# Layer 0 of an edge-softmax GNN kernel: three stages over the edges rewritten as one pass with a running maximum by blocks

### What does this kernel compute?

```python
# layer 0
feats = concatenate([edges, nodes[senders], nodes[receivers]])
h = relu(feats @ msg_w1 + msg_b1)                 # 256 wide
msgs = (h @ msg_w2 + msg_b2) @ msg_w3 + msg_b3
g = relu(msgs @ ag_w1 + ag_b1) @ ag_w2 + ag_b2
gate = (g @ ag_w3 + ag_b3)[:, 0]
w = exp(gate - segment_max(gate, receivers)[receivers])
attn = w / segment_sum(w, receivers)[receivers]
aggr = segment_sum(attn[:, None] * msgs, receivers)
out = ((relu(concatenate([nodes, aggr]) @ up_w1 + up_b1)) @ up_w2 + up_b2) @ up_w3 + up_b3
```

### What does the change do?

`edge_scores`, `softmax_weights` and `aggregate` are replaced by one stage, `message_layer`. The gathered sums stay in SBUF (24 pairs deep), so `payload_dram` goes. After every 8 pairs the block's 16 x 128 scores are turned to rows, scanned forward and backward for the maximum of each destination up to here, with the running value carried to the next block; the tile's sum so far is shrunk by the exponential of the drop, and the messages are weighed and added to one accumulator. The one-hot of the sum is made on ScalarE from a distance and a Relu. The gate's scores are made for two pairs at once from one PSUM bank, where there were two. In the plan's stage the attributes' three distinct bf16 parts are turned on TensorE, copied from PSUM by ScalarE and written three, two and one times to `attr_dram`, now 96 rows by edges, which the pass loads as it is. What only the plan needs is freed before the layer. `message_layer` has no counterpart line by line; its core and that of the new turn are these (what is left out of it are semaphores, small tiles and the stages `turn_edges`, `turn_carries` and `scan_rows`, which carry the maximum across the block as in `edge_layer`):

```diff
-STACK_BLOCKS = 8
+STACK_BLOCKS = 10
+TURN = 8
...
-            v.tensor_scalar(c.chunk_at[:], chunk[0:1, :], float(P * STACK), None, ALU.mult)
+            v.tensor_scalar(c.chunk_at[:], chunk[0:1, :], float(P), None, ALU.mult)
...
         @block.tensor
         def _(pe):
+            for n in range(2):
+                stack_turn(pe, n)
             pe.wait_ge(s_counted, TILES - 1)
             nc.tensor.matmul(ps_count[:], c.ones[:], count[:], start=True, stop=True).then_inc(s_total, 1)
+            for n in range(2, 4):
+                stack_turn(pe, n)
             pe.wait_ge(s_picked, KB)
...
+            for n in range(4, STACK_BLOCKS):
+                stack_turn(pe, n)
...
+def message_layer(nc, c, name, table):
...
+    Q = HM
+    F = HM + 1
+    R = BLOCK
+    RING = 3
...
+        got = st.sb("got", [P, BODY, 2, F])
...
+        p_dst = [st.ps(f"dst{i}", [P, 2 * Q]) for i in range(2)]
+        p_hid = [st.ps(f"hid{i}", [P, 4 * P]) for i in range(2)]
+        p_gate = st.ps("gate", [P, 4 * P])
+        p_sum = [st.ps(f"sum{i}", [P, 4 * P]) for i in range(2)]
+        p_row = st.ps("row", [P, 4 * P])
...
+                for j in range(2):
+                    sp.dma_start(attr_t[:, k % PAIRS, j * P:(j + 1) * P],
+                                 c.attr_dram[:, bass.ds(chunk[k % 2 * 2 + j], P)]).then_inc(s_attr[k % PAIRS], 16)
...
+            def pick(it, k):
+                q, n = it * BODY + k, k % PAIRS
+                if k % 2 == 0:
+                    tile[:] = load_four(nc, PE, c.tile_at[3 * Q], 2 * q, (TILES - 1) * 3 * Q)
+                pe.wait_ge(s_hot, q + 1)
+                need(pe, s_pre, q - 1)
+                pe.wait_ge(s_attr[n], 32 * (3 * it + k // PAIRS) + 32)
+                for j in range(2):
+                    to = p_dst[k % 2][:, j * Q:(j + 1) * Q]
+                    parts = table_flat[:, bass.ds(tile[k % 2 * 2 + j], 3 * Q)]
+                    nc.tensor.matmul(to, attr_t[:, n, j * P:(j + 1) * P], c.w_stack[:], start=True, stop=False)
+                    for part in range(3):
+                        last = nc.tensor.matmul(to, hot[:, n, j * P:(j + 1) * P], parts[:, part * Q:(part + 1) * Q],
+                                                start=False, stop=(part == 2))
+                last.then_inc(s_dst, 1)
...
+            def gate_hidden(it, k, q):
+                need(pe, s_score, q)
+                nc.tensor.matmul(p_gate[:], c.ones_bf[0:3, :], c.bg_parts[:].rearrange("n a d -> n (a d)"),
+                                 start=True, stop=False, skip_group_check=True)
+                pe.wait_ge(s_hid_t, it * BODY + k + 1)
...
+                    for j in range(2):
+                        for f in range(2):
+                            last = nc.tensor.matmul(p_gate[:, (i * 2 + j) * P:(i * 2 + j + 1) * P],
+                                                    hid_t[:, (k - 1 + i) % 3, f, j * P:(j + 1) * P], c.wg[:, f, :],
+                                                    start=False, stop=(f == 1), skip_group_check=True)
+                last.then_inc(s_gmm, 1)
+
+            def turn_scores(it, slot, b):
+                pe.wait_ge(s_block, b + 1)
+                need(pe, s_weight, b)
+                pe.sem_inc(s_held, 1)
+                nc.tensor.transpose(p_row[0:R, 0:P], score[:, slot, :], c.ident[:]).then_inc(s_turned, 1)
...
+            def turn_weights(it, slot, b):
+                pe.wait_ge(s_drop, b * 2 + 2)
+                pe.wait_ge(s_scan, b * 3 + 3)
+                pe.sem_inc(s_held, 1)
+                nc.tensor.matmul(p_row[:, COL_DROP:COL_DROP + 1], first_hot[:], drops[:], start=True, stop=True)
+                pe.wait_ge(s_exp, b + 1)
+                pe.sem_inc(s_held, 1)
+                nc.tensor.transpose(p_row[:, COL_WEIGHT:COL_WEIGHT + R], weight_row[:], c.ident[0:R, 0:R]
+                                    ).then_inc(s_back, 1)
+
+            def add(it, k):
+                q = it * BODY + k
+                if k % 2 == 0:
+                    pe.wait_ge(s_sum_hot, quad(it, k) + 1)
+                pe.wait_ge(s_weighed, q + 1)
+                need(pe, s_sum, 2 * q)
+                for j in range(2):
+                    at = k % 2 * 2 + j
+                    last = nc.tensor.matmul(p_sum[j][:, 0:F], sum_hot[:, k // 2 % 4, at * P:(at + 1) * P],
+                                            got[:, k, j, :], start=True, stop=True)
+                last.then_inc(s_mm, 1)
+
+            skewed(pe, [(5, at_block(turn_scores)), (8, at_block(turn_weights)), (0, pick), (2, turn_hidden),
+                        (6, at_block(turn_carries)), (3, at_quad(gate_hidden)), (17, add),
+                        (5, at_block(turn_edges))], 17, BODY)
+
...
+            def keep_weights(it, slot, b):
+                act.wait_ge(s_back, b + 1)
+                need(act, s_shrunk, b - 2)
+                nc.scalar.activation(shrink[:, slot, :], p_row[:, COL_DROP:COL_DROP + 1], ACT.Exp)
+                nc.scalar.copy(weight[:, slot, :], p_row[:, COL_WEIGHT:COL_WEIGHT + R]).then_inc(s_weight, 1)
+
+            def distances(it, k, q):
+                s = k // 2 % 2
+                need(act, s_sum_hot, q - 1)
+                for at in range(4):
+                    ins = nc.scalar.activation(away[:, s, at * P:(at + 1) * P], c.node_row[:], ACT.Abs,
+                                               bias=c.neg_local[:, bass.ds(4 * q + at, 1)])
+                ins.then_inc(s_away, 1)
+
+            def one_hot(it, k, q):
+                act.wait_ge(s_away, q + 1)
+                need(act, s_mm, 2 * q - 6)
+                nc.scalar.activation(sum_hot[:, k // 2 % 4, :], away[:, k // 2 % 2, :], ACT.Relu,
+                                     bias=c.ones[:, 0:1], scale=-1.0).then_inc(s_sum_hot, 1)
+
+            def weigh(it, k):
+                slot = k // BLOCK_PAIRS
+                act.wait_ge(s_weight, it * RING + slot + 1)
+                for j in range(2):
+                    at = k % BLOCK_PAIRS * 2 + j
+                    ins = nc.scalar.activation(got[:, k, j, :], got[:, k, j, :], ACT.Relu,
+                                               scale=weight[:, slot, at:at + 1])
+                ins.then_inc(s_weighed, 1)
+
+            skewed(act, [(0, indices), (7 + 8, at_block(exponent)), (8 + 8, at_block(keep_weights)),
+                         (2 + 8, relu_hidden), (16 + 6, at_quad(distances)), (16 + 7, at_quad(one_hot)),
+                         (16 + 8, weigh)], 24, BODY)
...
+            def gate_scores(it, k, q):
+                slot, first = k // BLOCK_PAIRS, k // 2 % 4 * 4
+                dve.wait_ge(s_gmm, q + 1)
+                need(dve, s_score, q)
+                if k % BLOCK_PAIRS == 1:
+                    need(dve, s_turned, it * RING + slot - 2)
+                for j in range(4):
+                    ins = v.scalar_tensor_tensor(p_gate[:, j * P:(j + 1) * P], p_gate[:, j * P:(j + 1) * P], 0.0,
+                                                 c.gate_w[:], ALU.max, ALU.mult,
+                                                 accum_out=score[:, slot, first + j:first + j + 1])
+                ins.then_inc(s_score, 1)
+                if k % BLOCK_PAIRS == BLOCK_PAIRS - 1:
+                    dve.wait_ge(s_score, q + 1)
+                    v.tensor_scalar(score[:, slot, :], score[:, slot, :], c.gate_b[:], None, ALU.add).then_inc(s_block, 1)
+
+            def scan_steps(it, slot, b):
+                dve.wait_ge(s_turned, b + 1)
+                dve.wait_ge(s_masks[slot], 48 * it + 48)
+                scan(fwd[:], masks[:, slot, 0:P], p_row[0:R, 0:P], cols[:, (slot - 1) % RING, 2:3], ALU.add,
+                     ALU.max).then_inc(s_scan, 1)
+                scan(bwd[:, rev], masks[:, slot, P:2 * P][:, rev], p_row[0:R, 0:P][:, rev], -BIG, ALU.add,
+                     ALU.max).then_inc(s_scan, 1)
...
+            def running_top(it, slot, b):
+                opened = cols[:, (slot - 1) % RING, 2:3]
+                dve.wait_ge(s_cols, b + 1)
+                need(dve, s_exp, b)
+                v.tensor_copy(cols[:, slot, :], p_row[0:R, COLS:COLS + 3]).then_inc(s_col, 1)
+                dve.wait_ge(s_col, b + 1)
...
+            def accumulate(it, k, j):
+                q = it * BODY + k
+                if k % 2 == 0 and j == 0:
+                    tile[:] = load_four(nc, DVE, c.tile_at[F], 2 * q, (TILES - 1) * F)
+                to = sums[:, bass.ds(tile[k % 2 * 2 + j], F)]
+                if k % BLOCK_PAIRS == 0 and j == 0:
+                    slot, b = k // BLOCK_PAIRS, it * RING + k // BLOCK_PAIRS
+                    need(dve, s_sum, 2 * q)
+                    v.tensor_tensor(to, to, shrink[:, slot, :].to_broadcast([P, F]), ALU.mult).then_inc(s_shrunk, 1)
+                    dve.wait_ge(s_shrunk, b + 1)
+                dve.wait_ge(s_mm, q + 1)
+                need(dve, s_sum, 2 * q + j)
+                v.tensor_tensor(to, to, p_sum[j][:, 0:F], ALU.add).then_inc(s_sum, 1)
+
```

(92 more changed lines are left out.)

536 lines of the change are left out of this document (161 added, 375 removed).

### Where does the old version spend its time?

One profiled execution on the slowest core, in us unless ns is written; L12 is line 12 of the kernel. 1 busy time (PEld: TensorE's weight loads), 2 busy tenths in 40 slices (PEclk: granted clock), 3 DMA queues, 4 the chain that ended last, 5 costly groups with the idle time before them and its releaser, 6 DMA issues. The chain is left out here.

```text
span 2404.3 us, 55569 instructions
## 1 busy us (share of the span) xinstructions
PE 1754.1 (73%) x11122; PEld 1420.1 (59%) x11123; DVE 1522.0 (63%) x4702; ACT 952.1 (40%) x2663; POOL 1281.1 (53%) x1385
## 2 busy tenths in 40 slices
PE   1106999999999599987756666677765676777773
PEld 1002888888888377766245555566633565666662
DVE  3715455555555699942657777777755777777675
ACT  0223333333333388833334334344433434334342
POOL 1321777777777000010177777777615777777770
PEclk9558999999999799999756787755566656555555
DMA  2222999999999388810155555555304444444441
GB/s 67 117 117 80 257 271 265 270 266 267 273 269 270 113 265 263 265 36 0 60 168 145 145 143 145 142 144 144 104 29 126 132 132 133 131 129 132 132 124 43
DMA packets 272133, 379.49 MB, mean 158 GB/s; under 512 B 101813, under 2 KB 171913, under 8 KB 270921
## 3 DMA queue, kind: packets, MB, share of 16 engines
q0 software_dynamic: 59904, 165.79, 25.7%
q1 hardware_dynamic: 180191, 146.56, 22.6%
q10 hardware_dynamic: 31929, 65.99, 7.3%
HBM read 287.34 MB, written 90.74 MB: 157 GB/s over the span
## 5 line engine op out<-in xcount | busy, mean ns | idle before, releaser
L1252 POOL DMA_INDIRECT edge_got<-gather_dram,edge_index x832 | 806.8, 970 | 290.8 <-issue 222.8
L1315 PE MATMUL edge_sum<-edge_got,edge_sum_hot 128*128 128x136 f32 (+1 forms) x1664 | 451.3, 420 | 245.5 <-DVE edge_got L1434 194.2
L1315 PEld LDWEIGHTS edge_sum<-edge_got,edge_sum_hot 128*128 128x128 f32 x1664 | 360.5, 298 | 288.8 <-issue 272.0
L1016 POOL DMA_INDIRECT score_got<-gather_dram,score_index x416 | 394.1, 947 | 170.6 <-issue 103.5
L1273 PE MATMUL edge_dst<-sums_table,edge_pick_hot 128*128 x2496 | 337.2, 291 | 81.9 <-DVE edge_prod L1376 61.6
L1273 PEld LDWEIGHTS edge_dst<-sums_table,edge_pick_hot 128*128 128x128 bf16 x2496 | 275.2, 133 | 133.0 <-issue 100.2
L1124 DVE TENSOR_TENSOR score_got<-score_dst,score_got 128x512 f32<-128x512 f32 x208 | 144.0, 692 | 261.7 <-PE score_dst L1049 249.0
L1376 DVE TENSOR_TENSOR edge_prod<-edge_dst,edge_got 128x512 f32<-128x512 f32 x208 | 143.6, 690 | 236.0 <-DMA edge_got<-gather_dram,edge_index 217.9
L1346 ACT ACTIVATE edge_away<-keep_node_row,keep_neg_local 128x128 f32<-128x128 f32 x832 | 265.1, 390 | 0.0
L1333 ACT ACTIVATE edge_weight_row<-edge_diff 128x128 f32<-128x128 f32 (+1 forms) x52 | 16.1, 309 | 581.1 <-DVE edge_diff L1423 581.1
L1075 PE MATMUL score_gate<-first_wg,score_hid_t 128*128 128x128 f32 x1664 | 236.9, 285 | 0.7 <-ACT score_hid_t L1097 0.7
(11 more groups left out here) (339 smaller groups left out, 2719.5 us busy)
## 6 DMA issues: line engine op xcount, KB each, us to landing
payload_dram<-score_got ACTq DMA_DIRECT2D x208, 257.0 KB
agg_pay<-payload_dram SPq DMA_DIRECT2D x208, 257.0 KB
edge_pick_hot<-hot_dram SPq DMA_DIRECT2D x208, 128.0 KB
score_local<-local_dram SPq DMA_DIRECT2D x104, 128.0 KB
hot_dram<-score_hot SPq DMA_DIRECT2D x104, 128.0 KB
edge_got<-gather_dram,edge_index POOLq DMA_INDIRECT x832
score_attr<-attr_dram SPq DMA_DIRECT2D x416, 24.0 KB
attr_dram<-stack_parts ACTq DMA_DIRECT2D x8, 1171.9 KB
```

Of the source, the lines that this page charges most:

```text
L1016: nc.gpsimd.indirect_dma_start(got[:, k, j, :], None, c.gather_dram[layer][:, :], bass.IndirectOffsetOnAxis(ap=index[:, k // 2, k % 2 * 2 ...
L1252: nc.gpsimd.indirect_dma_start(got[:, k, j, :], None, c.gather_dram[layer][:, :], bass.IndirectOffsetOnAxis(ap=index[:, k // 2 % 6, at:at ...
L1315: last = nc.tensor.matmul(p_sum[k % 4][:, j * F:(j + 1) * F], sum_hot[:, k // 2 % 4, at * P:(at + 1) * P], got[:, k, j, D:W], start=True, ...
```

### How long did it take before?

| what | value |
|---|---|
| median of 3 runs | 2402.76 us (2401.49 to 2410.77) |
| profiled execution, its own time | 2406.22 us |
| its span in the profile | 2404.3 us |
| PE busy (TensorE matmul) | 1754.1 us, 73% |
| DVE busy (VectorE) | 1522.0 us, 63% |
| POOL busy (GpSimd) | 1281.1 us, 53% |
| ACT busy (ScalarE) | 952.1 us, 40% |
| DMA moved | 379.49 MB |

### Did it help?

Run time went up by 11.0%.

| kernel | median us | range | ratio to the kernel before, 95% |
|---|---|---|---|
| before | 2402.12 (4 runs) | 2396.44 to 2410.77 | |
| changed | 2668.14 (4 runs) | 2659.29 to 2672.56 | 1.1099 [1.1055, 1.1144] |

The change costs 266 us. The profiled execution of the changed kernel took 2659.29 us, with a span of 2657.5 us; it is the shortest of its four, so the differences of the traces add up to 253 us.

What follows compares the result with a forecast made beforehand. PE's matmuls were taken to bound layer 0: 740 us, plus 25 for ends, 42 for waits and 5 for new turns, gave 812 against 801 us, 11 us slower. Forecast 2412 us, range 2362 to 2475 us.

Steps and rivals of the forecast that it cites:

- the attributes' new turns in the plan's stage: Before layer 0: passing through PSUM and ScalarE and waiting on the plan's matmuls adds 5 us.
- TensorE's floor: One pass of layer 0: PE's own matmuls take 3.56 us a pair, or 740 us for 208 pairs.
- the attributes' turns: Layer 0's scores: PE no longer turns attributes there, about 0.15 us a pair less than 2.64 us.
- the block's small turns: One pass of layer 0: PE's small turns for each block add an estimated 0.1 us a pair.
- The waits and the ends: One pass of layer 0: waits lose about 0.2 us a pair, 42 us; the ends add 25 us.
- clearing, filling and draining: Ends of the one pass: clearing the accumulator, filling and a drain of 17 pairs add 25 us.
- sums that must be free one pair on: One pass: a tie between the engines, one of the reasons given for losing about 0.2 us a pair, 42 us.
- three engines loaded at 80 to 97%: One pass: PE, ScalarE (2.9 us a pair) and VectorE (near 3) so loaded should lose about 0.2 us a pair.
- the drain at ScalarE's pace: End of the one pass: 17 pairs drain at ScalarE's pace, within 25 us that also cover clearing and filling.
- The prediction said that the payload's way out and back did not bound TensorE: Layer 0's scores: the removed payload traffic did not bound PE, busy 548.1 of 548.4 us with DMA at 0.96.

### Why was the prediction wrong?

**The main cause: one copy in the plan's stage.** The change came out at 2668.1 us in place of 2402.1 us, 266 us slower, for the most part because the plan's stage before layer 0 became 187 us longer; layer 0's edges, now one pass, took 73 us more. ScalarE copies the attributes that TensorE turned out of PSUM, fifty times 1000 bf16 values on 48 partitions, and writes consecutive values 80 bytes apart in SBUF. Each copy took 4.78 us. With the same copy walking in runs of 8 values (16 bytes), every value landing where it did, it took 0.985 us, and the kernel 2520.5 us: 148 of the 266 us. Written with no gaps at all it took 0.984 us, so 16-byte runs lose nothing, and neither reading bf16 from PSUM nor reading it 256 bytes apart was what made the copy slow. The Trainium skill, "Advanced Engine Details and Errata", section "Memory Cachelines", says that SBUF has lines of 16 bytes and that an access that goes to another line each time pays a penalty. The runs agree in that writes in runs of 16 bytes cost nothing extra; the penalty here was 3.8 us per 1000 bf16 writes on ScalarE, each 80 bytes from the one before.

**The step that failed.** The prediction gave the attributes' new turns in the plan's stage 5 us, as something that passes through PSUM and ScalarE and waits on the plan's matmuls. It never priced the copy or its DMAs by a row. The stage became 187 us longer, and three terms were in that: the strided writes, 148 us; the issue of three DMAs a block on ScalarE's own queue, 4.7 to 5.5 us between its casts and copies, which was worth 32 us when SyncE issued them (the projection started at 194.6 instead of 229.1 us); and a rest of 5 us, by which the projection then still started later than in the kernel before. Even the copy at its fast rate, with the rows of before as a guide (the Relu's 597 ns for 512 values, so an estimated 1.2 us for 1000), would have made fifty copies of some 58 us on a chain that ran from 74 to 156 us before. With the attributes' part alone in the old three stages the kernel took 2578.9 us, 178 us more than before: the same cause without the one pass. (The forecast names 2412 us, where its own sum, 2403 and 11, gives 2414; that changes nothing.)

**TensorE's floor came out near, partly by luck.** The prediction put TensorE's own work in the pass at 3.56 us a pair: 2.64 us of the old score stage, less 0.15 for the attributes' turns, plus 0.97 for the sums and 0.1 for the block's small turns. PE was busy 704.0 of 772 us at 3.935 us a pair, which is 3.59 us. But the 0.15 is not borne out: without the attributes' turns the old score stage took 541.2 in place of 548.2 us, 0.03 us a pair. Something else must have come out lower than the sum has it, and the runs don't say what, since matmuls overlap. The small turns' own records add up to 0.2 us a pair, and with the banks of the sums handed over one by one PE was busy only 3.48 us a pair, less than the 2.60 and 0.97 us of the stages it replaces.

**The waits and the ends were too small.** The prediction gave 0.2 us a pair or 42 us for waits, and 25 us for clearing, filling and draining. It counted from the first pair's turn of hidden values to the node update, which took 801 us before; in the changed kernel it took 870 us. Of these, 0.35 us a pair or 72 us are waits, and 52 us are what 208 pairs at 3.935 us leave, nearly all of it the drain. It named two reasons for the waits. The one, sums that must be free one pair on, was right: of 68 us that PE was idle in the steady part, 52 came before the sums' matmuls, nearly all until VectorE had emptied the banks. With VectorE's two additions of a pair side by side, the kernel took 13.6 us less; with each of the two sum banks also handed over on its own, another 56.7 us less, and layer 0's edges then took 811 us, against 809 us of the old three stages. The other reason, three engines loaded at 80 to 97%, was read too high: VectorE had 2.39 us a pair, not 3, and ScalarE 2.30, not 2.9, which is 61 and 59% of the time (some 3% of the records are missing). The prediction had multiplied mean durations by counts where the instructions overlap: the 832 distances of the attention layers, 390 ns each, are busy for 265.1 us and not 324.

**The drain.** The prediction had the drain at ScalarE's pace. In the changed kernel each pair of it was the sums' matmuls, then two additions, then the next, 3.4 us a pair. The matmuls took 2.05 us there, at a granted clock of 0.50, and 1.03 us in the steady part. With the banks handed over one by one the clock over the drain was 0.86 in place of 0.58, and 57 us fell to 36 us. So in these traces the wait costs twice: the clock fell to TensorE's lower level of 1.2 GHz, half of the full one, after the engine had stood idle 1.3 and 2.1 us before the sums of two pairs, waiting for the banks.

**What the saved traffic was worth.** The prediction said that the payload's way out and back did not bound TensorE. The share of the DMA engines fell from 0.96 in the old score stage to 0.43 in the pass, and 108 MB less were moved (379.5 to 271.6 MB), and the time did not follow: at its best here, one pass is as long as three stages, since TensorE does nearly the same matmuls in it.

**What stays open.** Writes by SyncE and the handover by banks were not run together; the two savings act in stages that follow each other, and their sum would give an estimated 2507.0 - 32.2 - 56.7 = 2418 us, still above before, where 2507.0 us is the kernel with 16-byte runs and the two additions side by side. How much of the 56.7 us is the wait itself and how much the clock was not separated. Whether DMA or TensorE held the old score stage at 2.60 us a pair was not tried.

### What carries over to other kernels?

Price every new operation of a side stage by a row, its strides included: when a copy must scatter 2-byte values, let the loop that is contiguous in the target be innermost, if only for 16 bytes, and let the source be the strided one, as PSUM was here. Count the issue time of a DMA on the queue of the engine that issues it, above all where that engine's chain sets the stage's end. When a pair of PSUM banks is passed between two engines, give each bank its own semaphore; waiting for both at both ends cost 57 us of 2507 us here. And add up busy times, not mean durations times counts, when you ask how loaded an engine will be.

### What did the runs show of the hardware?

- A ScalarE copy of 48 x 1000 bf16 from PSUM to SBUF: 4.78 us with writes 80 bytes apart, 0.985 us in runs of 16 bytes with reads 256 bytes apart, 0.984 us dense.
- Three DMAs from ScalarE's queue, from 16 partitions each, with 3, 2 and 1 copies of 5000 bf16 values, held the issuing queue for 4.7 to 5.5 us; the longest single issue was 4.6 us, the median 0.44 us.
- A GpSimd subtraction of 125 x 640 f32 takes 1.39 us, and took 10.4 us once, in the kernel with 16-byte runs, where VectorE was running its 24 operations of the plan, each with two inputs in SBUF:

```profile
99.41 13.59 DVE L440 SCALAR_TENSOR_TENSOR plan_tile_half<-early_step_row,plan_turn,plan_tile_half 128x416 f32<-128x416 f32 x24
...
103.84 10.41 POOL L1778 TENSOR_TENSOR stack_rest<-stack_x,stack_parts 125x640 f32<-125x640 f32 x1 [9.48 <-ACT stack_parts L1801]
...
113.03 1.67 DVE L442 TENSOR_TENSOR plan_tile<-plan_tile_half 128x416 f32<-128x416 f32 x1
...
114.74 0.59 DVE L443 TENSOR_TENSOR plan_chunk<-early_step_row,plan_tile 128x416 f32<-128x416 f32 x1
```

The GpSimd operation ends at 114.25 us, 1.25 us after the last of VectorE's 24 at 113.0 us, about its own length; and VectorE's next operation, of two inputs too, lasts 1.67 us, where the one behind it, of the same shape, lasts 0.59 us. The Trainium skill, "SBUF — State Buffer", section "SBUF: two separate sides", says that the two engines share a pair of ports which one of them locks for a whole instruction, and that a VectorE instruction with two SBUF inputs takes it against a GpSimd instruction that reads SBUF. The trace agrees: GpSimd was held, here through a whole series of VectorE's, and VectorE then for about 1 us by GpSimd. It cost that block of the stage about 9 us, once in the stage.
